# An eight-core attention and gate kernel: the first two gate units computed side by side, the last head's output kept whole

## The chip, the cores and the metric

The program runs on the 8 cores of one Trainium2 chip. Each core works alone on its share of the data, with no traffic to another. The time is that of the slowest core, in microseconds (us) on the device.

Names of the engines: PE is TensorE (matrix products), DVE is VectorE, ACT is ScalarE, POOL is GpSimd, and SP is the queue that issues the transfers.

## What is computed

Two layers on x of shape (4, 64, 64, 1024), batch, channel, f, t. The first is attention over t with 8 heads and a relative bias, the second a gate over t:

```python
def _gn(v, G=32, eps=1e-5):            # mean and variance over all but batch and group of t
    ...
    return ((g - m) / jnp.sqrt(s + eps)).reshape(v.shape)

xi = jnp.einsum('bcft,hc->bhft', x, w_in)           # on _gn(x)
qk = jnp.einsum('bct,dc->bdt', xr, w_qk)
sim = (jnp.einsum('bhnd,bhmd->bhnm', q, k) + bias) * scale
out = jnp.einsum('bhnm,bhmd->bhnd', softmax(sim), v)
x = x + jnp.einsum('bhft,ch->bcft', out, w_out)
...
gate = jax.nn.sigmoid(jnp.einsum('bcnd,ed->bcne', u, W) + b)   # u = _gn(x), over t
gated = u * gate
x = x + jnp.where(jnp.abs(gated) < threshold, 0.0, gated)
```

Two cores share a batch. Each does the attention of all heads and, of the output projection and the gate, half the columns (c, f), 2048 of them.

## The kernel before

**Stages.** Each engine runs a program of its own, written out in order, and waits on semaphores. First x is read and mixed into heads, with sums for the first norm. Then come eight heads of attention, each with 8 key tiles (TB = 8). Then the way into the gate, and the gate.

**Heads and rests.** A value wanted at more than 16 bits goes to PE as two 16-bit parts: a head (the rounded value) and a rest (value minus head). In an attention head, ACT takes the exponential and makes the head of the probabilities (L957). The rest is made by DVE (`p_rest`, L1276) for key tiles 0, 2, 4, 6, 7 and by POOL (`p_rest_pool`, L1034) for 1, 3, 5. `wait_rest` waits for the one who makes it.

**The last head's output.** `o_out` on DVE (L1282 to L1287) divides the sums in PSUM by the softmax's denominators and writes `of_head(h)`: the head's columns of `xrT`, which lie 8 words apart. For the moments of the second norm, DVE then multiplies this output by y of the last head (L1377, L1379; also 8 words apart in `yT`, where POOL's `share` adds the other heads' parts up), and adds up (L1380 to L1386). PE turns `xrT` round (L791, 16 transposes). ACT (L980) makes the head and DVE (`own_rest`, L1392) the rest of the turned output, for four quarters `cc` of 512 columns each. SP copies these parts into a stacked form for quarters 1 to 3 (L512). One PE product (L819) and a short DVE chain (`finish_norm`, L1197 to L1209) with a root by ACT (L982) give scale and shift of the second norm.

**Output projection and x1.** `outproj(cc, k)` is two products (L813 for quarter 0, L808 else) into one of three PSUM banks (4 to 6). `x1(cc, k)` on DVE (L1403) adds it to x. A block k is 128 values of t. It waits for the bank's reader three projections before.

**Into the gate's products.** `normalise` on ACT (L990) writes U, the normalised block. Its head is made by DVE (`head_part`, L1417), for quarter 0 and odd k by ACT (L994); its rest by POOL (`rest`, L1104), for quarter 0 and even k by DVE (L1427).

**The gate.** A unit is a quarter cc and an output block e: 8 blocks k, three products each (L840), into bank n % 4. There are 32 units, in the order of cc and then e, the last one in two halves (33 pieces). The pointwise loop runs one round per unit. ACT normalises block e of the next quarter and takes the sigmoid (L1008). DVE does x1 and the head of that block, multiplies U by the gate (L1441) and applies the threshold (L1443). ACT takes the absolute value between the two (L1013). POOL makes the rest of the block and adds x (L1116). SP stores the result (L520). Unit n also carries the projection for block e of the next quarter, in its middle. Unit n waits from 4 on for the sigmoid of unit n - 4.

`idle_products` (L564) are products whose result nobody reads.

Of the kernel before, what the change touches and what calls it, by code (L numbers as in the profile page):

```python
# [56 lines left out]
YBUFS = 4  # L57
UNITS = NCH * TB
# [60 lines left out]
def build(nc, x, x_own, weights, setup_weights, w_qk, W, C, out):  # L119
    ctx = ExitStack()  # L120
    with ctx:
# [193 lines left out]
        kn_rdy = sem("stacked_weights")  # L315
        on_ld = [sem(f"o_parts_stacked{cc}") for cc in range(1, NCH)]
# [60 lines left out]
        def wait_rest(eng, h, j):  # L377
            by_pool = sum(i in pool_rests(h) for i in range(j + 1))
            if j in pool_rests(h):
                eng.wait_ge(lo_pool, h * len(POOL_J) + by_pool)  # L380
            else:
                eng.wait_ge(lo_done, h * (TB - len(POOL_J)) + j + 1 - by_pool)

# [142 lines left out]
        def _(pe):  # L526
# [261 lines left out]
            pe.wait_ge(o_done, 2 * NH)  # L788
            for b in range(CB // 2):
                for k in range(TB):  # L790
                    mm = pe.transpose(bank(2 * b + k // 4)[:, (k % 4) * P:(k % 4 + 1) * P],  # L791
# [3 lines left out]
            def outproj(cc, k):  # L795
# [6 lines left out]
                if n >= 3:  # L802
                    pe.wait_ge(x1_done, n - 2)
                if cc:
                    if n == TB:
                        pe.wait_ge(kn_rdy, 3)
                    for r in range(2):
                        mm = pe.matmul(bank(4 + n % 3)[:, r * CH // 2:(r + 1) * CH // 2], oN[2 * (cc - 1) + r][:, k * P:(k + 1) * P],  # L808
# [3 lines left out]
                for l, part in enumerate((KH, KL)):  # L812
                    mm = pe.matmul(bank(4 + n % 3), oS[:, cc, k * P:(k + 1) * P], part[:, :, :].rearrange("p f c -> p (f c)"),  # L813
# [3 lines left out]
            idle_products(bank(5), 1)  # L817
            pe.wait_ge(mom_rdy, 2)
            pe.matmul(bank(7)[:, 0:2 * TB], gavg, mom[:, :, :].rearrange("p a k -> p (a k)"),  # L819
                      start=True, stop=True).then_inc(gm_rdy, 1)  # L820

            for k in range(TB):
                outproj(0, k)


            for n in range(PIECES):
                cc, e, a, z = piece(n)
                s = cc % 2
                if n >= 4:
                    pe.wait_ge(gate_rdy, n - 3)  # L830
                elif n % 2 == 0:

                    pe.wait_ge(os_lo, n + 2)
                for k in range(TB):
                    if k == TB // 2 and cc + 1 < NCH:
                        outproj(cc + 1, e)
# [8 lines left out]
        def _(act):  # L845
# [131 lines left out]
            for cc in range(NCH):  # L977
                rows = slice(64 * (cc % 2), 64 * (cc % 2) + 64)
                act.wait_ge(own_rdy, cc // 2 + 1)
                nc.scalar.activation(oS[rows, cc, :], pair(2 * (cc // 2))[rows, :], ACT.Copy).then_inc(os_hi, 1)  # L980
# [18 lines left out]
            for k in range(TB):  # L999
                normalise(0, k)  # L1000
            for n in range(PIECES):
                cc, e, a, z = piece(n)
                if cc + 1 < NCH:
                    normalise(cc + 1, e)
# [11 lines left out]
        def _(pool):  # L1016
# [19 lines left out]
            def share(h):  # L1036
# [5 lines left out]
                nc.gpsimd.tensor_tensor(last_y, last_y, ytmp, ALU.add).then_inc(y7_add, 1)  # L1042
# [8 lines left out]
            def head(prev, cur, nxt):  # L1051
                if nxt is None:
                    share(prev - 1)
                for j in pool_rests(cur):
                    p_rest_pool(cur, j)
# [64 lines left out]
        def _(dve):  # L1120
# [157 lines left out]
            def o_out(h):  # L1278
# [4 lines left out]
                dve.wait_ge(o_inv, h + 1)  # L1283
                for a in range(2):
# [103 lines left out]
            def own_rest(cc):  # L1388
# [3 lines left out]
                nc.vector.tensor_tensor(oS[rest, cc, :], pair(2 * (cc // 2))[rows, :], oS[rows, cc, :],  # L1392
# [4 lines left out]
            def x1(cc, k):  # L1397
# [5 lines left out]
                nc.vector.scalar_tensor_tensor(out=cols, in0=bank(4 + n % 3), scalar=1.0 / WO_UP, in1=cols,  # L1403
# [3 lines left out]
            step(nc.vector.scalar_tensor_tensor(out=gm[:, :, :], in0=bank(7)[:, 0:2 * TB].rearrange("p (a k) -> p a k", a=2),  # L1407
# [11 lines left out]
            for k in range(1, 4):  # L1419
                x1(0, k)  # L1420
                if k == 2:
                    own_rest(1)
            for k in range(TB):
# [4 lines left out]
                if k + 4 < TB:  # L1428
                    x1(0, k + 4)
# [79 lines left out]
```

## Time and profile before

| | us |
|---|---|
| median of 3 runs | 497.72 (496.19 to 497.95) |
| profiled execution | 498.6 |
| its span, slowest core (core 3) | 496.7 |
| spans of the other cores | 490.8 to 494.8 |
| PE busy on core 3 | 455.2 (92%) |
| DVE, ACT, POOL busy on core 3 | 358.4, 313.7, 189.2 |

All times of the trace are counted from the first instruction of their core. The spans of the eight cores differ by 6 us although all run the same program. On core 3 the last head ends near 303 us, and the gate's products run from 318 us to the end.

### The profile page before, as it was taken

The page shows a single profiled execution, that of the slowest core. Times are in us where ns is not written, and L with a number is a line of the kernel's source. Part 1 is how long each engine was busy: PE and PEld are TensorE (multiplying, and loading weights), DVE is VectorE, ACT ScalarE, POOL GpSimd, SP SyncE. Part 2 cuts the span into 40 slices and gives each one's busy share as a digit, 9 for nine tenths or more (in the row PEclk, how much of TensorE's full clock was granted, in tenths as well). Part 3 has the DMA queues.
Part 4 walks back from the last instruction along what each step waited for, and adds up shares of the span by engine and source line. Part 5 has one row for each costly group of instructions (what it writes and reads, how often), then busy time and mean ns, then how long its engine had stood idle before and what let it go on. Part 6 is the DMA issues. An engine that isn't in the chain of part 4 may idle for free.

```text
span 496.7 us, 9724 instructions; the slowest of 8 cores (490.8 to 496.7 us)
## 1 busy us (share of the span) xinstructions
PE 455.2 (92%) x3916; PEld 246.0 (50%) x3916; DVE 358.4 (72%) x543; ACT 313.7 (63%) x450; POOL 189.2 (38%) x143
## 2 busy tenths in 40 slices
PE   0789979879999999999999997799999999999995
PEld 0234346436565656565656565244444444444444
DVE  1397868998898989898989988976654444443234
ACT  2549856969798989888888876833434334332222
POOL 0000025525171818171817680324444434433222
PEclk9989989989999999999999999799999999999999
DMA  7999936000505141423020440131111111111111
GB/s 201 330 335 331 316 109 128 4 7 1 160 16 121 55 110 65 95 81 86 5 74 8 159 182 1 33 85 42 65 42 44 64 44 43 65 42 44 63 44 63
DMA packets 22844, 46.74 MB, mean 94 GB/s; under 512 B 8768, under 2 KB 11328, under 8 KB 21776
## 3 DMA queue, kind: packets, MB, share of 16 engines
q1 hardware_dynamic: 22800, 46.13, 30.4%
q8 instruction: 31, 0.51, 0.4%
q14 instruction: 13, 0.11, 0.1%
HBM read 34.93 MB, written 8.42 MB: 87 GB/s over the span
## 4 chain that ended last, share of the span: by engine, by line
PE 78%; DVE 15%; DMA 4%; issue 1%; ACT 1%; SPq 0%; DVEq 0%; ACTq 0%
PE ps L840 34%; PE ps L627 7%; DVE mxp L1259 5%; PE ps L656 4%; PE ps L696 4%; PE ps L697 4%; DVE area L1276 3%; PE ps L577 3%; PE ps L582 3%; PE ps L720 3%; PE ps L722 2%; DMA xT<-x 2%; PE ps L728 2%; PE ps L701 2%; DMA area<-area 2%; PE ps L545 2%
## 5 line engine op out<-in xcount | busy, mean ns | idle before, releaser
L840 PE MATMUL ps<-area,WH 128*128 128x512 f16 (+1 forms) x528 | 154.7, 376 | 0.0
L840 PE MATMUL ps<-area,WL 128*128 128x512 f16 (+1 forms) x264 | 99.2, 376 | 0.0
L1034 POOL TENSOR_TENSOR area<-area 128x1024 f16<-128x1024 f32 x25 | 54.3, 2173 | 87.4 <-ACT area L957 87.3
L1259 DVE TENSOR_REDUCE mxp<-ps 128x1 f32<-128x512 f32 x128 | 80.1, 679 | 3.3 <-PE ps L660 2.6
L840 PEld LDWEIGHTS ps<-area,WH 128*128 128x128 f16 x528 | 51.9, 98 | 55.5 <-issue 2.2
L957 ACT ACTIVATE area<-area 128x1024 f16<-128x1024 f32 x64 | 67.6, 1057 | 13.5 <-PE ps L728 12.2
L952 ACT ACTIVATE area<-ps 128x512 f32<-128x512 f32 x128 | 68.9, 588 | 8.7 <-PE ps L701 3.9
L1116 POOL TENSOR_TENSOR yT<-xrT,xT 128x512 f32<-128x512 f32 (+1 forms) x32 | 40.1, 1252 | 81.7 <-DVE xrT L1443 81.7
L1276 DVE TENSOR_TENSOR area<-area 128x1024 f16<-128x1024 f32 x39 | 60.1, 1542 | 8.9 <-ACT area L957 8.6
L1441 DVE TENSOR_TENSOR xrT<-area,yT 128x512 f32<-128x512 f32 (+1 forms) x33 | 30.7, 930 | 44.0 <-ACT yT L1008 43.3
L656 PE MATMUL ps<-area 112*128 112x512 f16 x128 | 47.2, 383 | 5.1 <-DVE area L1247 1.9
L990 ACT ACTIVATE area<-xT,nmr,rstd 128x512 f32<-128x512 f32 x32 | 25.7, 812 | 39.1 <-DVE xT L1403 39.0
L696 PE MATMUL ps<-area 112*128 112x512 f16 x128 | 49.1, 384 | 0.2
L697 PE MATMUL ps<-area 128*128 128x512 f16 x128 | 49.0, 383 | 0.0
L1104 POOL TENSOR_TENSOR area<-area 128x512 f16<-128x512 f32 x28 | 32.3, 1155 | 40.2 <-DVE area L1417 20.4
L1008 ACT ACTIVATE yT<-ps,small_weights 128x512 f32<-128x512 f32 (+1 forms) x33 | 22.2, 671 | 39.1 <-PE ps L840 39.0
L720 PE MATMUL ps<-area 128*128 128x65 f16 x512 | 40.9, 192 | 1.0 <-ACT area L957 0.5
L1013 ACT ACTIVATE xrT<-xrT 128x512 f32<-128x512 f32 (+1 forms) x33 | 20.4, 617 | 32.9 <-DVE xrT L1441 32.9
L722 PE MATMUL ps<-area 128*128 128x66 f16 x512 | 40.9, 194 | 0.0
L840 PEld LDWEIGHTS ps<-area,WL 128*128 128x128 f16 x264 | 26.0, 98 | 30.1 <-issue 1.1
L1443 DVE SCALAR_TENSOR_TENSOR xrT<-xrT,small_weights 128x512 f32<-128x512 f32 (+1 forms) x33 | 24.3, 736 | 22.6 <-ACT xrT L1013 22.6
L872 ACT ACTIVATE area<-xT 128x1024 f32<-128x1024 f32 x32 | 31.5, 1056 | 10.7 <-DMA xT<-x 10.7
(175 smaller groups left out, 785.3 us busy)
## 6 DMA issues: line engine op xcount, KB each, us to landing
xT<-x SPq DMA_DIRECT2D x16, 1024.0 KB, 15.2
xT<-x_own SPq DMA_DIRECT2D x8, 1024.0 KB, 6.8
out<-yT SPq DMA_DIRECT2D x31, 256.0 KB, 2.5
xT<-W SPq DMA_DIRECT2D x8, 512.0 KB, 4.7
WL<-w_qk SPq DMA_DIRECT2D x1, 1792.0 KB, 22.2
area<-bias_vectors SPq DMA_DIRECT2D x16, 96.0 KB, 3.4
area<-area SPq DMA_DIRECT2D x24, 64.0 KB, 2.3
area<-bias_vectors SPq DMA_DIRECT2D x16, 48.0 KB, 6.0
```

The lines of the kernel that those rows point to most:

```text
L656: mm = pe.matmul(MB, QA[s][0:KROWS, i * P:(i + 1) * P], KA[s][0:KROWS, half * CH:(half + 1) * CH], start=True, stop=True)
L696: pe.matmul(o, KA[s][0:KROWS, j * P:(j + 1) * P], QA[s][0:KROWS, cols], start=True, stop=False)
L697: mm = pe.matmul(o, KB[s][:, j * P:(j + 1) * P], QB[s][:, cols], start=False, stop=True)
L720: pe.matmul(otile(i, 0, NF + 1), Phi[j % 2][:, cols], V[s][:, j, 0:NF + 1], start=(j == 0 and i % 4 == 0), stop=False, skip_group_check=True)
L722: pe.matmul(otile(i, 0, OW), Phi[j % 2][:, cols], V[s][:, j, VHI:VW], start=False, stop=False, skip_group_check=True)
L840: mm = pe.matmul(bank(n % 4)[:, 0:z - a], wp[:, k, e * P:(e + 1) * P], gp[s][:, k, a:z], start=(k == 0 and l == 0), stop=(k == TB - 1 and ...
L952: nc.scalar.activation(P32[j % 2][:, half * CH:(half + 1) * CH], turn_bank(2 * j + half), ACT.Exp, scale=SCALE).then_inc(e_done, 1)
L957: nc.scalar.activation(Phi[j % 2], P32[j % 2], ACT.Copy).then_inc(hi_done, 1)
L1034: nc.gpsimd.tensor_tensor(Plo[j % 2], P32[j % 2], Phi[j % 2], ALU.subtract).then_inc(lo_pool, 1)
L1116: nc.gpsimd.tensor_tensor(Y[n % YBUFS][:, 0:z - a], gated[n % 2][:, 0:z - a], xT[:, e, cc * CH + a:cc * CH + z], ALU.add).then_inc(y_rdy, 1)
L1259: nc.vector.tensor_reduce(mxp[:, i, half:half + 1], MB, AX.X, ALU.max).then_inc(m_free, 1)
L1276: nc.vector.tensor_tensor(Plo[j % 2], P32[j % 2], Phi[j % 2], ALU.subtract).then_inc(lo_done, 1)
```

## The change

- PE computes units 0 and 1 side by side, in banks 0 and 1: as soon as block k of quarter 0 has its head, four products are issued (two for each unit), and when its rest is there, two more. The projections of quarter 0 are issued between them, two ahead, into banks 4 and 5. Before, all eight projections came first, then unit 0, then unit 1.
- The projections of quarter 1 for blocks 0 to 3 are in unit 2, and from unit 3 on each unit carries the one for the next block. The pointwise loop's x1, normalise, head and rest run one block further ahead.
- The turned output lies in banks 2, 3 and 6, 7. ACT makes the own heads of quarters 2 and 3 after the eight blocks of quarter 0, and DVE their rests after it too; before, all four heads came ahead of the root.
- The last head's output is written by DVE to `yo`, a tile in one piece, and ACT copies it to its columns of `xrT`; PE's transposes wait for that copy. The last y goes to `ytmp`, in one piece too. The sums are made from these two.
- There are six more idle products on PE: 2 before the norm's product in place of 1, then 1 before and 4 after the first two projections.
- In head 0, POOL waits for DVE's rest of key tile 0 before it makes that of key tile 1.

The diff, cut to its core:

```diff
+        o7_out = sem("last_output_scaled")
+        o7_done = sem("last_output_in_place")
...
+        OWN_PAIR = (2, 6)
+        def wait_u_head(eng, k):
+            if k % 2 == 0:
+                eng.wait_ge(gh_rdy, k // 2 + 1)
+            else:
+                eng.wait_ge(gh_act, k // 2 + 1)
+        def out_bank(n):
+            return bank(4 + n % 2) if n < TB else bank(4 + n % 3)
...
-            pe.wait_ge(o_done, 2 * NH)
+            pe.wait_ge(o7_done, 2)
             for b in range(CB // 2):
                 for k in range(TB):
-                    mm = pe.transpose(bank(2 * b + k // 4)[:, (k % 4) * P:(k % 4 + 1) * P],
+                    mm = pe.transpose(bank(OWN_PAIR[b] + k // 4)[:, (k % 4) * P:(k % 4 + 1) * P],
                                       xrT[:, k, b * P:(b + 1) * P], ident)
                 mm.then_inc(own_rdy, 1)
...
+                if n == TB:
+                    pe.wait_ge(os_lo, NCH)
+                if n >= TB:
                     pe.wait_ge(x1_done, n - 2)
+                elif n >= 2:
+                    pe.wait_ge(x1_done, n - 1)
...
-            idle_products(bank(5), 1)
+            idle_products(bank(5), 2)
             pe.wait_ge(mom_rdy, 2)
-            pe.matmul(bank(7)[:, 0:2 * TB], gavg, mom[:, :, :].rearrange("p a k -> p (a k)"),
+            pe.matmul(bank(0)[:, 0:2 * TB], gavg, mom[:, :, :].rearrange("p a k -> p (a k)"),
                       start=True, stop=True).then_inc(gm_rdy, 1)
-            for k in range(TB):
-                outproj(0, k)
-            for n in range(PIECES):
+            idle_products(bank(1), 1)
+            outproj(0, 0)
+            outproj(0, 1)
+            idle_products(bank(1), 4)
+            def first_units(k, l, wp, gp):
+                for e in range(FIRST):
+                    mm = pe.matmul(bank(e), wp[:, k, e * P:(e + 1) * P], gp[0][:, k, :],
+                                   start=(k == 0 and l == 0), stop=(k == TB - 1 and l == 2))
+                    if k == TB - 1 and l == 2:
+                        mm.then_inc(mm_rdy, 1)
+            for k in range(TB + 1):
+                if k + 2 < TB:
+                    outproj(0, k + 2)
+                if k < TB:
+                    wait_u_head(pe, k)
+                    first_units(k, 0, WH, GH)
+                    first_units(k, 1, WL, GH)
+                if k:
+                    wait_u_rest(pe, 0, k - 1)
+                    first_units(k - 1, 2, WH, GL)
+            for n in range(FIRST, PIECES):
                 cc, e, a, z = piece(n)
                 s = cc % 2
                 if n >= 4:
                     pe.wait_ge(gate_rdy, n - 3)
-                elif n % 2 == 0:
-                    pe.wait_ge(os_lo, n + 2)
+                elif n == 2:
+                    pe.wait_ge(os_lo, 2)
                 for k in range(TB):
-                    if k == TB // 2 and cc + 1 < NCH:
-                        outproj(cc + 1, e)
+                    if n == FIRST and k >= TB - 2 - FIRST:
+                        outproj(1, k - TB + 2 + FIRST)
+                    elif k == TB // 2 and FIRST < n < UNITS - TB - 1:
+                        outproj((n + 1) // TB + 1, (n + 1) % TB)
...
             load_table(ACT.Sqrt)
-            for cc in range(NCH):
+            for a in range(2):
+                tiles = slice(4 * a, 4 * a + 4)
+                act.wait_ge(o7_out, a + 1)
+                nc.scalar.activation(of_head(NH - 1)[:, tiles, :], yo[:, tiles, :], ACT.Copy).then_inc(o7_done, 1)
+            def own_head(cc):
                 rows = slice(64 * (cc % 2), 64 * (cc % 2) + 64)
                 act.wait_ge(own_rdy, cc // 2 + 1)
-                nc.scalar.activation(oS[rows, cc, :], pair(2 * (cc // 2))[rows, :], ACT.Copy).then_inc(os_hi, 1)
+                nc.scalar.activation(oS[rows, cc, :], pair(OWN_PAIR[cc // 2])[rows, :], ACT.Copy).then_inc(os_hi, 1)
+            own_head(0)
+            own_head(1)
...
+            own_head(2)
+            own_head(3)
+            normalise(1, 0)
             for n in range(PIECES):
                 cc, e, a, z = piece(n)
-                if cc + 1 < NCH:
-                    normalise(cc + 1, e)
+                if n + 1 < UNITS - TB:
+                    normalise((n + 1) // TB + 1, (n + 1) % TB)
...
-                nc.gpsimd.tensor_tensor(last_y, last_y, ytmp, ALU.add).then_inc(y7_add, 1)
+                nc.gpsimd.tensor_tensor(last_y if h < NH - 2 else ytmp, last_y, ytmp, ALU.add).then_inc(y7_add, 1)
...
+                    if cur == 0 and j == POOL_J[0]:
+                        wait_rest(pool, 0, 0)
                     p_rest_pool(cur, j)
...
+            rest(1, 0)
             for n in range(PIECES - 1):
                 cc, e, a, z = piece(n)
-                if cc + 1 < NCH:
-                    rest(cc + 1, e)
+                if n + 1 < UNITS - TB:
+                    rest((n + 1) // TB + 1, (n + 1) % TB)
...
+                if h == NH - 1:
+                    dve.wait_ge(yo_sum, NH - 1)
+                    nc.vector.tensor_tensor(so[:, :, h].rearrange("p (a q) -> p a q", a=2), both[:, :, :, NF], inv, ALU.mult)
+                    for a in range(2):
+                        tiles = slice(4 * a, 4 * a + 4)
+                        nc.vector.tensor_tensor(yo[:, tiles, :], both[:, a, :, 0:NF],
+                                                inv[:, a].unsqueeze(2).to_broadcast((P, 4, NF)), ALU.mult).then_inc(o7_out, 1)
+                    return
...
-            o7 = of_head(NH - 1)
-            dve.wait_ge(o_done, 2 * NH)
+            o7 = yo
+            dve.wait_ge(o7_out, 2)
             dve.wait_ge(y7_add, NH - 1)
-            step(nc.vector.scalar_tensor_tensor(out=last7[:, 0], in0=o7, scalar=GL7[:, NH - 1:NH], in1=head_of(yT, NH - 1),
+            step(nc.vector.scalar_tensor_tensor(out=last7[:, 0], in0=o7, scalar=GL7[:, NH - 1:NH], in1=ytmp,
...
-            for k in range(1, 4):
-                x1(0, k)
-                if k == 2:
-                    own_rest(1)
+            x1(0, 1)
             for k in range(TB):
                 if k % 2 == 0:
                     head_part(0, k)
                     dve.wait_ge(gh_rdy, k // 2 + 1)
                     nc.vector.tensor_tensor(GL[0][:, k, :], U[0][:, k, :], GH[0][:, k, :], ALU.subtract).then_inc(gl_dve, 1)
-                if k + 4 < TB:
-                    x1(0, k + 4)
+                if k + 2 < TB:
+                    x1(0, k + 2)
+                if k == 4:
+                    own_rest(1)
             for cc in range(2, NCH):
                 own_rest(cc)
+            x1(1, 0)
+            head_part(1, 0)
             for n in range(PIECES):
                 cc, e, a, z = piece(n)
-                if cc + 1 < NCH:
-                    x1(cc + 1, e)
-                    head_part(cc + 1, e)
+                if n + 1 < UNITS - TB:
+                    x1((n + 1) // TB + 1, (n + 1) % TB)
+                    head_part((n + 1) // TB + 1, (n + 1) % TB)
```

## Rows read from the trace of the kernel before

**Rows 1.** Spans and mean granted clock of the cores 0, 3 and 6.
```profile
core 0: 492.7 us, clock 0.975
core 3: 496.7 us, clock 0.979
core 6: 494.8 us, clock 0.986
```

**Rows 2.** Chain of waits, core 3, last head to gate: start us, us, what.
```profile
303.10 0.22 DVE osum L1282
...
304.57 1.21 DVE area L1377
...
305.80 1.11 DVE area L1379
...
308.11 1.22 DVE wqkH L1392
...
318.02 5.03 PE ps L840 x12
323.05 0.22 PE ps L808 x2
323.27 5.18 PE ps L840 x24
```

**Rows 3.** Timeline, core 3, same stretch: start us, us, engine, operation.
```profile
302.90 1.53 PE L564 MATMUL ps<-pack 128*128 128x384 f32 x4
...
305.72 3.10 ACT L980 ACTIVATE wqkH<-ps 64x1024 f16<-64x1024 f32 x3 [2.87 <-PE ps L791]
...
311.88 1.50 ACT L990 ACTIVATE area<-xT,nmr,rstd 128x512 f32<-128x512 f32 x2
...
321.81 1.53 DVE L1427 TENSOR_TENSOR area<-area 128x512 f16<-128x512 f32 x1
```

**Rows 4.** Groups by line and shape, core 3: busy us, mean ns, idle before.
```profile
L1443 DVE SCALAR_TENSOR_TENSOR xrT<-xrT,small_weights 128x512 f32<-128x512 f32 x31 | 23.3, 752 | 21.6 <-ACT xrT L1013 21.6
...
L1417 DVE CAST area<-area 128x512 f16<-128x512 f32 x28 | 12.9, 460 | 21.2 <-ACT area L990 21.2
...
L1287 DVE TENSOR_TENSOR xrT<-ps,osum 128x256 f32<-128x256 f32 x16 | 8.9, 610 | 0.0
...
L937 ACT ACTIVATE area<-xrT,GL 128x512 f32<-128x512 f32 x7 | 8.5, 1210 | 0.0
```

**Rows 5.** Core 3 in stretches of 1 us: PE to POOL, granted clock, DMA.
```profile
318.00:319.00 1.00, 1.00 (x4) 0.29 (x2) 0.99 (x2) 1.00 (x2) 0.00 (x0) 0.50 0.43 107
```

**Rows 6.** Timeline, core 3, second and third units of the gate.
```profile
331.03 0.68 DVE L1403 SCALAR_TENSOR_TENSOR xT<-ps,xT 128x512 f32<-128x512 f32 x1
...
333.10 1.15 POOL L1104 TENSOR_TENSOR area<-area 128x512 f16<-128x512 f32 x1 [0.64 <-DVE area L1417]
333.17 1.63 DVE L1441 TENSOR_TENSOR xrT<-area,yT 128x512 f32<-128x512 f32 x1
...
336.17 0.68 DVE L1403 SCALAR_TENSOR_TENSOR xT<-ps,xT 128x512 f32<-128x512 f32 x1
```

**Rows 7.** Timelines, start of head 0: core 3, then below it core 0.
```profile
103.59 2.13 POOL L1034 TENSOR_TENSOR area<-area 128x1024 f16<-128x1024 f32 x1 [3.39 <-ACT area L957]
...
104.20 2.60 DVE L1276 TENSOR_TENSOR area<-area 128x1024 f16<-128x1024 f32 x1
...
104.54 1.23 DVE L1276 TENSOR_TENSOR area<-area 128x1024 f16<-128x1024 f32 x1
104.58 3.17 POOL L1034 TENSOR_TENSOR area<-area 128x1024 f16<-128x1024 f32 x1 [4.05 <-ACT area L957]
```

**Rows 8.** Core 3, one stretch as in rows 5; core 0, timeline and chain.
```profile
108.00:109.00 1.00, 1.00 (x5) 0.45 (x3) 1.00 (x3) 1.00 (x2) 0.00 (x0) 0.50 0.07 16
...
299.97 0.21 DVE L1282 RECIPROCAL osum<-ps 128x8 f32<-128x8 f32 x1 [0.51 <-PE ps L728]
...
324.54 5.18 PE ps L840 x24
```

More of the change, by code:

```diff
@@ L57 @@
 YBUFS = 4
+FIRST = 2
 UNITS = NCH * TB
@@ L801, in outproj @@
                     pe.wait_ge(on_ld[cc - 1], 6 * 16)
-                if n >= 3:
+                if n == TB:
+                    pe.wait_ge(os_lo, NCH)
+                if n >= TB:
                     pe.wait_ge(x1_done, n - 2)
+                elif n >= 2:
+                    pe.wait_ge(x1_done, n - 1)
                 if cc:
@@ L807, in outproj @@
                     for r in range(2):
-                        mm = pe.matmul(bank(4 + n % 3)[:, r * CH // 2:(r + 1) * CH // 2], oN[2 * (cc - 1) + r][:, k * P:(k + 1) * P],
+                        mm = pe.matmul(out_bank(n)[:, r * CH // 2:(r + 1) * CH // 2], oN[2 * (cc - 1) + r][:, k * P:(k + 1) * P],
                                        KN[:, :, :].rearrange("p f c -> p (f c)"), start=True, stop=True)
@@ L812, in outproj @@
                 for l, part in enumerate((KH, KL)):
-                    mm = pe.matmul(bank(4 + n % 3), oS[:, cc, k * P:(k + 1) * P], part[:, :, :].rearrange("p f c -> p (f c)"),
+                    mm = pe.matmul(out_bank(n), oS[:, cc, k * P:(k + 1) * P], part[:, :, :].rearrange("p f c -> p (f c)"),
                                    start=l == 0, stop=l == 1)
                 mm.then_inc(op_rdy, 1)
-            idle_products(bank(5), 1)
+            idle_products(bank(5), 2)
             pe.wait_ge(mom_rdy, 2)
-            pe.matmul(bank(7)[:, 0:2 * TB], gavg, mom[:, :, :].rearrange("p a k -> p (a k)"),
+            pe.matmul(bank(0)[:, 0:2 * TB], gavg, mom[:, :, :].rearrange("p a k -> p (a k)"),
                       start=True, stop=True).then_inc(gm_rdy, 1)
-            for k in range(TB):
-                outproj(0, k)
-            for n in range(PIECES):
+            idle_products(bank(1), 1)
[19 more added lines that the diff above has]
+            for n in range(FIRST, PIECES):
                 cc, e, a, z = piece(n)
@@ L1391, in own_rest @@
                 dve.wait_ge(os_hi, cc + 1)
-                nc.vector.tensor_tensor(oS[rest, cc, :], pair(2 * (cc // 2))[rows, :], oS[rows, cc, :],
+                nc.vector.tensor_tensor(oS[rest, cc, :], pair(OWN_PAIR[cc // 2])[rows, :], oS[rows, cc, :],
                                         ALU.subtract).then_inc(os_lo, 1)
@@ L1402, in x1 @@
                 dve.wait_ge(op_rdy, n + 1)
-                nc.vector.scalar_tensor_tensor(out=cols, in0=bank(4 + n % 3), scalar=1.0 / WO_UP, in1=cols,
+                nc.vector.scalar_tensor_tensor(out=cols, in0=out_bank(n), scalar=1.0 / WO_UP, in1=cols,
                                                op0=ALU.mult, op1=ALU.add).then_inc(x1_done, 1)
             dve.wait_ge(gm_rdy, 2)
-            step(nc.vector.scalar_tensor_tensor(out=gm[:, :, :], in0=bank(7)[:, 0:2 * TB].rearrange("p (a k) -> p a k", a=2),
+            step(nc.vector.scalar_tensor_tensor(out=gm[:, :, :], in0=bank(0)[:, 0:2 * TB].rearrange("p (a k) -> p a k", a=2),
                                                 scalar=1.0 / TOK, in1=first[:, :, :], op0=ALU.mult, op1=ALU.add))
```

## The prediction

> **What bounds the kernel now.** I read the clocks and spans of all cores first [rows 1]: the granted clock is nearly full everywhere, but core 3, which sets the time, ends 4 us behind core 0. Busy shares say nothing of where an engine waits, so the chain of waits comes next. From 323.27 us until PE's last product the chain is PE alone: 24 products in 5.18 us, 0.216 us each, and 0.22 us for an output projection between them [rows 2]. That stretch, 31 whole units and two halves, has no idle time to win. What can be won lies ahead of it: from 303.10 the chain runs through DVE for some 15 us (the last head's output, the sums, the first own rest, the group norm, the first normalised blocks), and PE stands by. The first unit then takes 5.03 us for 12 products [rows 2], twice the pace, since the granted clock is at 0.50, its lower level of 1.2 GHz [rows 5]. Unit 1 ends 2.59 us after the 323.27 + 5.18 + 0.22 of the second projection in it, so at 331.27. Elsewhere only head 0 matters, where POOL and DVE meet [rows 7].
>
> **The last head's output.** DVE now writes both halves to `yo`, whole, and reads it and `ytmp` in place of two tiles with a step of 8 words. The two halves took 0.61 us each for 256 words [rows 4]; half of a 512-word operation out of PSUM (0.68, [rows 6]) is 0.34. Bounds 0.34 to 0.61; I take 0.40, as width is the nearer row, and a merged small one saves a little: 0.35 saved in all. The two products of 1.21 and 1.11 us [rows 2] become like the contiguous one of 0.752 [rows 4] and a plain one of the same width, 0.69: 0.9 saved, between 0 and 1.0. The sums come 1.2 us earlier, at 306.85 instead of 308.08. POOL's last share writes to `ytmp`, long before: nothing. But PE's 16 transposes, which began when DVE's second half ended, at 304.57 [rows 2], now wait for two copies by ACT. Each half of such a copy is bounded by half of 0.8 (a plain pass of ACT, two in 1.50 us, [rows 3]) and half of 1.21 (one with stepped reads, [rows 4]), 0.4 to 0.6; the second can start once DVE's second half is there at 304.2. Transposes at 304.9, 0.3 later (0 to 0.7). ACT's first own head began at 305.72 and takes 1.03 (three in 3.10, [rows 3]); it now ends near 307.1, after the sums. The first own rest on DVE, at 308.11 before [rows 2], so starts at 307.15: 0.95 us gained out of 1.2, because the new copy ends last.
>
> **From there to the first product.** The chain to the norm is unchanged. ACT used to do four own heads ahead of the root; it does two, and the other two move behind the eight first blocks, where their readers (os_lo 3 and 4) are wanted only in unit 2. ACT's first normalisation moves from 311.88 [rows 3] to 310.95. Block 0 takes 0.8, and DVE's head of it 0.46 [rows 3, 4]: PE can start units 0 and 1 at 312.3, with block 0 alone, not at 317.8 with all eight projections done. The change also puts six more idle products on PE. Four take 1.53 us at full clock [rows 3]; the four between the second and the third projection end near 310.9 and the third projection is read at 311.5, both ahead of 312.3. At half clock they would end at 312.5 and cost about 1 us, part of rival 1.
>
> **Two units side by side.** The PE work is 48 products at 0.216 and six projections of two, at the same pace: 10.4 + 2.6 = 13.0 us. Beside it DVE has seven of 0.69, four heads of 0.46, four rests of 0.69 and an own rest of 1.22, about 10.5 us. Each projection is two steps ahead of its use, so the round of 0.43 (PE), 0.69 (DVE), 0.8 twice (ACT) is 2.7 to 3.0 us against two PE steps of 2 x 1.73. It fits with little to spare. By hand, block by block, PE waits 0.2 us. Cover that can fail: POOL makes four rests of 1.15 us, and a DVE rest beside one took 1.53 instead of 0.69 [rows 3]. If all four fall on DVE, up to 3 us. Unit 1 would end at 312.3 + 13.0 + 0.2 = 325.5 (up to 328.5).
>
> **What is handed on.** By then the before had two projections of quarter 1 done: 0.43 us still due. And the pointwise loop is now late. Its first projection of quarter 1 sits in unit 2, 2.6 us behind unit 1's end; projection 0.4, x1 0.69, normalise 0.8, head 0.46 and the second projection's wait bring the loop's first round to 5.0 us behind it. When late, a round takes 5.14 us, as POOL's rest blocks the gate's product (1.63 us for a 0.69 one) [rows 6]; PE's unit takes 5.40. Unit 8 needs the last rest of quarter 1, from round 6: 5.0 + 6 x 5.14 + 3.2 (x1 to POOL's end, [rows 6]) = 39.1 us after unit 1. PE gets there after 6.06 (unit 2, four projections) + 5 x 5.40 + 4.76 = 37.8. So **a new wait of 1.2 us in unit 8** (0 to 2). Unit 16 by the same count has 2 us to spare.
>
> Core 3: 331.27 - 325.5 - 0.43 - 1.2 = **4.1 us**. Core 0 lost less to the clock: its unit 1 ends at 324.54 + 2.59 = 327.13, 27.2 us after its reciprocal [rows 8]; after the change 22.4: 4.8 - 1.6 = **3.1 us**.
>
> **The wait in head 0.** POOL's first rest (j = 1) now waits for DVE's of j = 0. On core 3 POOL began 0.6 us ahead and DVE took 2.60; on core 0 DVE was first and took 1.23, POOL 3.17 [rows 7]. On five of the eight cores (1, 2, 3, 6, 7; core 3's row stands for them) DVE took 2.6. ACT's next exponential and PE wait for DVE there, nobody for POOL before two blocks later: 1.37 us off the path on those five, nothing on the others (0 if POOL's end, 0.6 us later, is what counts). The Trainium skill's page "SBUF — State Buffer", section "Who interferes with whom", says a DVE operation with two SBUF inputs and a GpSimd one that reads SBUF exclude each other, and that the first to start blocks the other. Both rows agree. The same rule speaks against the change in the two-unit stretch, where four POOL rests run beside DVE's; by it, with POOL first each time, the time would be that of rival 3. Core 3 lost 2.1 us more than core 0 from there to the last reciprocal (106.80 to 303.10 against 105.77 to 299.97), with its clock at 0.50 right after that stall [rows 7, 8]. I take it that this fall goes with the stall before it.
>
> **Sum by core.** Core 0: 492.7 - 3.1 = 489.6. Core 3: 496.7 - 4.1 - 1.4 - 2.1 = 489.1. Core 6: 494.8 - 3.1 - 1.4 = 490.3, the slowest. The profiled execution took 498.6, 1.9 over its span, and lay 0.9 above the median of 497.7: 490.3 + 1.9 - 0.9 = **491.3 us**, 6.4 less than before.
>
> **Rivals.** (1) The clock falls in the two-unit stretch, or before it. For: in the before it did so while PE was served one projection at a time. Against: PE has hardly a gap there now. As in [rows 5], some 6 us at half pace cost 3 more: 494.3. (2) The gain in head 0 is not had, or other cores hide it: without the 1.4 core 6 ends at 491.7, and without its 3.5 core 3 at 492.6: 492.7 to 493.6. (3) Two units side by side are bound by the round through three engines, with DVE blocked by each POOL rest: 3 us, 494.3. With (1) together 497.3, no change. (4) **Slower:** the late loop's round is not 5.14. If POOL's addition of y (1.27 us) also shuts DVE out once in a round, the round is about 5.8; it decides from 5.40 on, where PE's own unit ends. Then unit 8 waits 5.2 us, and units 16 and 24 some 3 each, 11.8 in place of 1.2: 491.3 + 10.6 = 502. Against: the same order of the same operations gave 5.14 in a row four times [rows 6], with the y addition beside x1, which reads PSUM. (5) The first copy of ACT is slow and the transposes set the sums: 1 us at most, in the range.
>
> **Chances.** Forecast 0.55; (1) 0.14; (2) 0.12; (3) 0.08; (1) with (3) 0.05; (4) 0.06. For the forecast the unknown sizes give 489 to 493 (unit 8's wait, the head-0 loss of each core, the strided copies). The range for 8 in 10 takes in (1) to (3): 488.8 to 495.2. A measurement here can tell 0.5%, 2.5 us. Faster by more than that (under 495.2): 0.84; within: 0.09; slower: 0.07.
>
> **What would show it.** Granted clock 1.00 from 303 to 326. Unit 1 ending 22.4 us after the last reciprocal. The transposes 0.3 us later after it, the first own rest 0.95 earlier. A wait of PE for POOL's rest at the first products of unit 8's last blocks, 1.2 us, and nothing at unit 16. All DVE rests of head 0's j = 0 at 1.23 us. The forecast is wrong if PE waits round by round in the units (rival 4), or for x1 in the two-unit stretch.

## The result, and the profile after

| | before | after |
|---|---|---|
| median of nine executions each | 497.94 us | 494.26 us |
| ratio, 95% interval | | 0.992 (0.9898 to 0.9942) |
| profiled execution, its slowest span | 498.6, 496.7 (core 3) | 494.26, 492.3 (core 1) |
| median core's span, profiled execution | 492.5 | 488.5 |

The kernel became faster by 0.8%, 4.0 us of 497.7. The forecast was 491.3, 6.4 us less. The direction and the range hold; the size is 2.4 us too large. (The ratio leaves out executions in which one die or both ran at a lower clock; the plain medians, 3.7 us apart here, and the times given for the experiments don't.)

Spans and granted clocks of cores 0, 1, 3 and 6, kernel after, beside [rows 1]:

```profile
core 0: 488.0 us, clock 0.993
core 1: 492.3 us, clock 0.980
...
core 3: 489.0 us, clock 0.985
...
core 6: 489.0 us, clock 0.985
```

Core 3 came out at 489.0 (489.1 forecast), though by luck, as the part on the sum by core shows. Core 0 gained 4.7 us where 3.1 were forecast (2.8 of them behind the reciprocal), and now core 1 is the slow one, 3.3 us behind the next.

Chain of waits, kernel after, core 1, from the last head to unit 2; L1466 is x1, L1480 the head of a block, L1455 an own rest (start us, us, what), beside [rows 2]:

```profile
302.55 0.22 DVE osum L1337
...
302.87 0.42 DVE area L1344
...
303.32 1.15 ACT xrT L1021 x2
...
304.51 1.97 PE ps L807 x16
306.48 1.29 PE ps L580 x4
307.77 0.13 PE ps L839 x2
307.90 0.74 PE ps L580 x2
308.64 0.86 PE ps L833 x4
309.50 2.58 PE ps L580 x8
...
312.51 0.86 PE ps L849 x4
...
317.30 0.69 DVE xT L1466
...
319.75 1.23 DVE wqkH L1455
...
321.69 0.34 DVE area L1480
...
322.08 3.19 PE ps L849 x14
325.28 2.59 PE ps L881 x12
```

The chain lay on DVE for some 15 us before; here it lies mostly on PE, except for 4.7 us of DVE's work within the two-unit stage (317.30 to 322.04). L580 are the idle products, L833 the projections of quarter 0, L849 the products of units 0 and 1. The first gate product (L849) starts 9.8 us after the reciprocal (312.35 by PE's own timeline), and the two units are done at 325.28, 22.7 after it. In the kernel before it was 27.2 on core 0. The idle products stand in the chain three times, which the forecast had excluded.

Timeline of the same core: the sums on DVE, then the first own rest, x1, the idle products and the first normalised block, beside [rows 3]:

```profile
303.65 0.75 DVE L1440 SCALAR_TENSOR_TENSOR area<-area,GL 128x512 f32<-128x512 f32 x1
304.44 0.69 DVE L1442 TENSOR_TENSOR area<-area 128x512 f32<-128x512 f32 x1
...
306.69 1.22 DVE L1455 TENSOR_TENSOR wqkH<-ps,wqkH 64x1024 f16<-64x1024 f32 x1 [0.38 <-ACT wqkH L1026]
...
309.18 0.69 DVE L1466 SCALAR_TENSOR_TENSOR xT<-ps,xT 128x512 f32<-128x512 f32 x1 [0.38 <-PE ps L833]
309.34 2.74 PE L580 MATMUL ps<-pack 128*128 128x384 f32 x8
...
310.81 1.52 ACT L1039 ACTIVATE area<-xT,nmr,rstd 128x512 f32<-128x512 f32 x2 [0.26 <-DVE nmr L1264]
```

Granted clock (the column before the last two), same core, stretches of 4 us in the two-unit stage, beside [rows 5]:

```profile
311.00:315.00 4.00, 4.00 (x19) 1.86 (x18) 3.22 (x7) 3.29 (x5) 1.16 (x1) 1.00 0.00 0
315.00:319.00 4.00, 4.00 (x20) 1.78 (x19) 2.93 (x5) 2.89 (x5) 1.16 (x1) 1.00 0.01 4
319.00:323.00 4.00, 3.92 (x19) 1.61 (x18) 3.66 (x6) 2.63 (x4) 1.16 (x1) 1.00 0.10 25
```

PE loses 0.3 us here in all: from its first gate product on, 58 products stand 0.216 us apart but for one place. Its clock stays at 1.00 on all eight cores from the reciprocal to the last gate product. Waits of PE in the whole gate (us in total, times, longest), and below them two rounds of the pointwise loop, beside [rows 6]:

```profile
PE ps L881 <- POOL area L1158: 1.1, 1, 1.1
```

```profile
335.19 0.68 DVE L1466 SCALAR_TENSOR_TENSOR xT<-ps,xT 128x512 f32<-128x512 f32 x1
...
337.26 1.16 POOL L1158 TENSOR_TENSOR area<-area 128x512 f16<-128x512 f32 x1 [0.64 <-DVE area L1480]
337.33 1.63 DVE L1505 TENSOR_TENSOR xrT<-area,yT 128x512 f32<-128x512 f32 x1
...
340.33 0.68 DVE L1466 SCALAR_TENSOR_TENSOR xT<-ps,xT 128x512 f32<-128x512 f32 x1
```

The round is 5.14 us, and there is one wait of 1.1 us, in unit 8. After it PE runs without a wait to its last product, 184.75 us after the reciprocal on all eight cores. Before, this distance was 187.5 on five cores, 187.7 and 188.0 on two, 188.5 on core 3.

Start of head 0 on core 3, beside [rows 7]: POOL waits, and DVE's rest takes 1.22 in place of 2.60.

```profile
104.09 1.22 DVE L1331 TENSOR_TENSOR area<-area 128x1024 f16<-128x1024 f32 x1
...
105.40 2.13 POOL L1086 TENSOR_TENSOR area<-area 128x1024 f16<-128x1024 f32 x1 [5.30 <-DVE area L1331]
```

### The profile page after: what moved, and what is told of

It reads as the page before. It is cut to its first block, busy times and chain, and to the rows that moved or that the text cites. A ratio compares the mean times of both kernels' runs of the same rounds, so it can differ in the third digit from the quotient of the medians.

```text
span 492.3 us, 9751 instructions; the slowest of 8 cores (487.2 to 492.3 us)
## 1 busy us (share of the span) xinstructions
PE 457.2 (93%) x3928; PEld 248.0 (50%) x3928; DVE 368.1 (75%) x542; ACT 313.8 (64%) x452; POOL 189.6 (39%) x143
## 4 chain that ended last, share of the span: by engine, by line
PE 70%; DVE 17%; ACT 5%; DMA 4%; issue 2%; POOL 0%; SPq 0%; DVEq 0%; ACTq 0%; POOLq 0%
PE ps L881 25%; PE ps L643 7%; DVE mxp L1314 5%; DVE area L1331 4%; PE ps L672 4%; PE ps L593 4%; PE ps L712 3%; PE ps L713 3%; PE ps L598 3%; PE ps L580 3%; PE ps L736 2%; PE ps L738 2%; DMA xT<-x 2%; DVE xrT L1505 2%; PE ps L744 2%
## 5 line engine op out<-in xcount | busy, mean ns | idle before, releaser
L881 PE MATMUL ps<-area,WH 128*128 128x512 f16 (+1 forms) x496 | 143.3, 372 | 1.1 <-POOL area L1158 1.1
L881 PE MATMUL ps<-area,WL 128*128 128x512 f16 (+1 forms) x248 | 92.2, 372 | 0.0
L998 ACT ACTIVATE area<-area 128x1024 f16<-128x1024 f32 x64 | 67.7, 1057 | 12.7 <-PE ps L744 11.3
L881 PEld LDWEIGHTS ps<-area,WH 128*128 128x128 f16 x496 | 48.3, 98 | 51.7 <-POOL area L1158 1.6
L1331 DVE TENSOR_TENSOR area<-area 128x1024 f16<-128x1024 f32 x39 | 58.4, 1501 | 9.8 <-ACT area L998 9.6
L1505 DVE TENSOR_TENSOR xrT<-area,yT 128x512 f32<-128x512 f32 (+1 forms) x33 | 45.3, 1371 | 23.3 <-ACT yT L1060 20.0
L881 PEld LDWEIGHTS ps<-area,WL 128*128 128x128 f16 x248 | 24.2, 98 | 27.6
L643 PE MATMUL ps<-area,wqkH 128*128 128x512 f16 x128 | 38.1, 379 | 0.0
```

Source lines behind the costliest of these rows:

```text
L643: mm = pe.matmul(out_bank, wp[:, k, h * P:(h + 1) * P], xs[:, k, half * CH:(half + 1) * CH], start=(k == 0 and l == 0), stop=(k == CB - 1 ...
L881: mm = pe.matmul(bank(n % 4)[:, 0:z - a], wp[:, k, e * P:(e + 1) * P], gp[s][:, k, a:z], start=(k == 0 and l == 0), stop=(k == TB - 1 and ...
L998: nc.scalar.activation(Phi[j % 2], P32[j % 2], ACT.Copy).then_inc(hi_done, 1)
L1331: nc.vector.tensor_tensor(Plo[j % 2], P32[j % 2], Phi[j % 2], ALU.subtract).then_inc(lo_done, 1)
L1505: nc.vector.tensor_tensor(g, U[cc % 2][:, e, a:z], gate[n % 2][:, 0:z - a], ALU.mult).then_inc(gd_rdy, 1)
```

## How the experiments are read

The device time is that of the slowest core, and which core that is changes. In 53 executions of the kernel before, each of the eight was the slowest, between 3 and 11 times, and the means of the eight spans agree within 0.7 us. The slowest lies 3.4 us behind the median core on average (its excess), the device time 1.9 behind the slowest. So beside the ratio each experiment has two finer marks: the mean over its executions of the **median core's** span, and, in its profile, the **distance** from the last reciprocal to the last gate product, equal to 0.1 us on all cores that nothing holds up there; where one number is given, it is theirs. The kernel before has 492.1 and 187.5; the one after 488.45 and 184.75. The four runs from "The added idle products taken out" on were made on a chip on which the kernel before stood at 493.6, and the changed kernel was not run there, so they are compared with it by the distance alone.

## Experiments: one part at a time

**Without the wait in head 0.**

```diff
-                    if cur == 0 and j == POOL_J[0]:
-                        wait_rest(pool, 0, 0)
```

> The changed kernel without POOL's new wait in head 0; all else as changed. Theory: on cores where POOL is ready first, its rest of key tile 1 starts ahead of DVE's rest of key tile 0, which then takes 2.6 us in place of 1.23, and these cores end 1.4 us later (about 489.8 us in place of 488.4); cores where DVE is first stay the same. The slowest core moves by 0 to 1.4 us, so a time of 494 to 495.5. Rival (POOL's end is what counts, not DVE's): every DVE rest may take 2.6 us and no core ends later than in the changed kernel.

Measured: 494.27 us, ratio 0.9946 (0.9921 to 0.9971), median core 489.6, 1.1 above the changed kernel. Core 3, start of head 0:

```profile
103.21 2.12 POOL L1086 TENSOR_TENSOR area<-area 128x1024 f16<-128x1024 f32 x1 [3.39 <-ACT area L998]
103.82 2.59 DVE L1329 TENSOR_TENSOR area<-area 128x1024 f16<-128x1024 f32 x1
```

POOL was first on seven of eight cores. There DVE took 2.6 to 3.0 us, and from the start of that rest to the last reciprocal it was 196.5 us on four of them and 196.9 to 197.3 on the other three; on core 6, where DVE was first, 1.23 and 195.1. The 1.4 us reach the end.

**The wait alone, in the kernel before.**

```diff
                 for j in pool_rests(cur):
+                    if cur == 0 and j == POOL_J[0]:
+                        wait_rest(pool, 0, 0)
                     p_rest_pool(cur, j)
```

> The kernel before with POOL's wait in head 0 alone. Theory: every core's first DVE rest takes 1.23 us and the way from its start to the last reciprocal is 195.1 us on all cores without a disturbance (196.5 before on the five where POOL was first); median core 491.5 instead of 492.5, the time 0.5 to 1.5 us less than before, 496.5 to 497.5. Rival: the slow core's loss of 3.5 us hangs on this stall and goes with it; then the time is 3 us less, near 495, and no core ends over 2 us behind the median.

Measured: 495.33 us, ratio 0.9963 (0.9931 to 0.9995), median core 491.1, so 1.0 gained. The slowest core still lay 2.55 us behind the median one. So the excess did not go with the stall, and the rival fell.

**The last head's output in one piece, in the kernel before** (with ACT's copy; the rest as before).

```diff
+            for a in range(2):
+                tiles = slice(4 * a, 4 * a + 4)
+                act.wait_ge(o7_out, a + 1)
+                nc.scalar.activation(of_head(NH - 1)[:, tiles, :], yo[:, tiles, :], ACT.Copy).then_inc(o7_done, 1)
             for cc in range(NCH):
```

> The kernel before with the last head's output and last y whole, and ACT's copy into place, alone. Theory: the sums come 1.2 us earlier after the last reciprocal (3.75 us instead of 4.98), the transposes 0.5 later (1.96 instead of 1.49), the first own rest 0.87 earlier (4.14 instead of 5.01) as it waits for ACT's head. What follows shifts by the same, but all four own heads stay ahead of the root on ACT, which then start 0.5 later than before: the root waits for them, so the first normalised block comes only 0 to 0.4 earlier, and the time is within 0.5 us of before. Rival: the 0.87 us comes through whole.

Measured: 498.26 us, ratio 0.9984 (0.9956 to 1.0013), median core 492.1: nothing. The chain on core 1 says why:

```profile
300.94 1.15 ACT xrT L982 x2
...
302.13 1.11 PE ps L793 x8
...
303.26 1.02 ACT wqkH L986
...
304.30 1.02 ACT wqkH L986
...
305.35 1.02 ACT wqkH L986
...
306.39 0.68 ACT wqkH L986
...
307.43 0.22 ACT tiny L988
```

The first own rest comes 0.85 us earlier (4.15 after the reciprocal, 5.00 before), but the root stands on ACT behind the new copies and all four own heads, and the first normalisation comes 0.14 us later than before (distance 187.6 at best, for 187.5). By this row the whole output can be worth something only with the two own heads moved; moving them alone was not tried.

**One unit ahead in place of two** (`FIRST = 1`).

```diff
-FIRST = 2
+FIRST = 1
```

> The changed kernel with one unit in place of two in the first stage; unit 1 follows whole. Theory: PE is then served block by block at the pace of DVE and ACT, some 1.5 us a block, so unit 0 alone ends about when both do now, less 1 to 2 us (20.6 to 22 us after the last reciprocal), and unit 1 takes 5.2 + 0.6 us more: 3.5 to 5 us on every core, 497.5 to 499 us. With PE idle half the time, the granted clock may fall to 0.50 there, which adds up to 3. Rival: PE's own work sets the stage and the order is free; then unit 0 ends 5 us earlier and nothing is lost.

Measured: 496.32 us, ratio 0.9984 (0.9956 to 1.0013), median core 491.0, distance 187.3, 2.6 us over two units. (On cores 4 and 7 it was 188.6, with the clock at 0.50 from 20 to 24 us after the reciprocal.) This is less than the 3.5 to 5 expected: three projections are done by the end of unit 1, and the wait in unit 8 is gone. Of the 2.75 us that the change gains behind the last reciprocal, the other parts by themselves keep only 0.2; what two abreast would gain without them was not tried.

**Idle products between the projections, in the kernel before**, to keep the clock up.

```diff
             for k in range(TB):
                 outproj(0, k)
+                if 3 <= k < TB - 1:
+                    idle_products(bank(7)[:, P:4 * P], 1)
```

> The kernel before with one idle product behind each of the projections 3 to 6 of quarter 0, where PE waits for x1; the order of the units is not touched. It asks what the clock alone is worth. Theory: the fall to 0.50 ahead of the first unit goes on most cores, and with it 1.7 us on the cores that had one such fall there: last gate product 185.8 to 186.0 us after the last reciprocal in place of 187.5. So 1.6 of the 2.75 us that the change gains in this stretch would be the clock, the rest the order. Rival: the stretch ahead is still too thin, the clock falls as before and 187.5 stays.

Measured: 498.69 us, ratio 0.9994 (0.9968 to 1.0019), median core 492.1, distance 187.5. A miss. The clock did stay up on six of the eight cores (on cores 0 and 2 it fell once, from 7 to 10 us after the reciprocal); core 4, one stretch of 2 us, kernel before and then this one (busy us of PE, PEld, DVE, ACT, POOL, granted clock, DMA):

```profile
312.00:314.00 2.00, 2.00 (x6) 0.78 (x7) 1.97 (x4) 2.00 (x3) 0.69 (x1) 0.56 0.42 101
```

```profile
312.00:314.00 2.00, 1.62 (x8) 0.70 (x8) 1.97 (x4) 1.64 (x3) 1.09 (x1) 1.00 0.40 98
```

But PE now ran ahead into waits for DVE. PE's waits for DVE's rests on core 4 from 298 to 330, and DVE's last rest of quarter 0 with the products that wait for it; below them the same rest in the kernel before:

```profile
PE ps L842 <- DVE area L1429: 1.5, 2, 1.0
```

```profile
317.20 1.54 DVE L1429 TENSOR_TENSOR area<-area 128x512 f16<-128x512 f32 x1
...
318.80 0.60 PE L842 MATMUL ps<-area,WH 128*128 128x512 f16 x2 [0.44 <-DVE area L1429]
```

```profile
316.81 1.54 DVE L1427 TENSOR_TENSOR area<-area 128x512 f16<-128x512 f32 x1
```

In the kernel before, DVE's column is as full (1.97 of each 2 us), and that rest ends 20.2 us after the reciprocal in both kernels (318.35 with the reciprocal at 298.13; 318.74 with it at 298.51). At half clock PE reached it just in time. So where the clock falls as on core 4, from 7.3 to 10.7 and from 14.1 to 17.5 us after the reciprocal, the half clock cost nothing. It cost 0.2 to 1.0 us on the three cores (5, 2, 3) where it lasted 6.8 us without a break, and the more the later it began (11.3, 11.8 and 12.9 us after the reciprocal). How many cores lose by it differs between executions: in the run with the wait alone, where this stretch is the same, it was six of eight, 0.2 to 0.7 us, one of them by a fall as early as 6.4 us after the reciprocal (core 2 here lost 0.2 in the same way). On the mean of eight cores the distance is 187.7 and 187.8 in these two profiles and 187.5 here. So the full clock by itself is worth some 0.2 to 0.3 us on the mean, not the 1.6 expected.

## Experiments: what the change itself lost

**The added idle products taken out.**

```diff
-            idle_products(bank(5), 2)
+            idle_products(bank(5), 1)
...
-            idle_products(bank(1), 1)
             outproj(0, 0)
             outproj(0, 1)
-            idle_products(bank(1), 4)
```

> The changed kernel without its six added idle products: one ahead of the norm's product as before, none around the first projections. Theory: the first block then comes 0.4 us sooner (first normalisation 7.9 us after the last reciprocal instead of 8.26, since the idle product ahead of the first projection no longer holds up x1), but PE has a gap of 2.8 us ahead of the first units and on most cores the granted clock falls to 0.50 in the two-unit stretch, which costs 1.7 to 3 us there: median core 489.5 to 491 in place of 488.45. Rival: the clock stays at 1.00 as PE's work before and after is dense enough, and the median core ends 0.4 to 0.6 us sooner, near 487.9.

Measured: 493.25 us, ratio 0.989 (0.9856 to 0.9925), median core 489.7. First normalisation 7.91 us after the reciprocal (8.27 with them), as the theory had it. Distance 184.2 on six cores, but 185.9 and 185.7 on two, where PE paused ahead of the two units and the clock fell, not on most cores as expected. Core 2, the lower level in the column before the last two:

```profile
308.00:310.00 2.00, 1.08 (x5) 0.45 (x6) 1.58 (x4) 1.81 (x3) 0.11 (x1) 0.90 0.00 0
310.00:312.00 2.00, 2.00 (x6) 0.72 (x5) 1.12 (x3) 1.02 (x2) 1.05 (x1) 0.50 0.00 0
```

**Fewer of them: none ahead of the first projection, three behind the second.**

```diff
-            idle_products(bank(1), 1)
             outproj(0, 0)
             outproj(0, 1)
-            idle_products(bank(1), 4)
+            idle_products(bank(1), 3)
```

> The changed kernel without the idle product ahead of the first projection, and with three instead of four behind the second. Theory: x1 of block 0 is no longer held up by PE (0.38 us), first normalisation at 7.9 us after the last reciprocal, and the third projection no longer comes last behind idle products (eight of their instructions take 2.58 us, six 1.94): unit 1 ends 0.4 to 0.6 us sooner, 22.0 to 22.2 us after the reciprocal, the clock stays at 1.00: median core 488.0. Rival: one of the two gaps is enough to let the clock fall, as in the run without any; then 489.5 or more.

Measured: 493.2 us, ratio 0.9868 (0.9838 to 0.9899), median core 488.9, distance 184.2 on all eight with the clock at 1.00. So the two idle calls left out here cost the changed kernel 0.55 us on every core, and the four that stay spare what two cores in eight lost in the profile of the run before (1.5 and 1.7 us).

**Products of the rests one block later, in output block 0 of each quarter.**

```diff
+                if e == 0:
+                    for k in range(TB + 1):
...
+                        if k:
+                            wait_u_rest(pe, cc, k - 1)
+                            mm = pe.matmul(bank(n % 4), WH[:, k - 1, e * P:(e + 1) * P], GL[s][:, k - 1, :],
+                                           start=False, stop=k == TB)
```

> The changed kernel; in the first unit of quarters 1 to 3 PE takes the products of a block's head first and those with its rest one block later, as in the first two units. Theory: unit 8's wait of 1.1 us for POOL's last rest shrinks to 0.2 to 0.4, since that rest is needed 1 us later, and the head is there 1.2 us before the rest; nothing takes its place, as PE sets the rest of the stage: 0.7 to 0.9 us less on every core, median 487.65. Rival: the loop being late is what counts and the wait comes back at unit 9 or 16: median core 488.4 as before.

Measured: 494.72 us, ratio 0.9906 (0.9873 to 0.9939), median core 489.1. The wait in unit 8 shrinks from 1.1 to 0.4 us, as expected, but the distance only by 0.4, to 184.33, where 0.7 to 0.9 were expected. Where the other 0.3 went stays open.

**This and fewer idle products together.** No edit beyond those two.

> Both edits together: rests one block later in the first unit of a quarter, and less idle products. Theory: the two gains lie in different stretches and add up: 1.1 to 1.4 us, median core 487.2, time near 492.5 against 493.7 of the changed kernel. Rival: unit 1's earlier end only lengthens the wait at unit 8 (the loop's first round hangs on a projection within unit 2, so it should move along), and the sum is that of one edit, 487.65.

Measured: 493.54 us, ratio 0.988 (0.9844 to 0.9916), median core 488.6, distance 183.75: the two add up to 1.0 (1.1 to 1.4 expected).

**The changed kernel once more**, for a partner on the chip of the next two.

> The changed kernel again, nothing edited, to stand beside the next three on one chip. Theory: last gate product 184.75 us after the last reciprocal on every core; the slowest core ends 2.5 to 3.5 us behind the median core, as in the kernel before, since what holds a core back (the clock at 0.50 near 70 and 100 us, late copies in the heads) lies ahead of the changed part. Time 0.8 to 1.1% under before. Rival: the slow cores go with the head-0 stall and the excess shrinks to under 2 us.

Measured: 501.95 us, ratio 0.9908 (0.9874 to 0.9941), median core 488.0, its slowest 2.55 us behind it.

**Quarter 1's rests made by DVE, not POOL.**

```diff
                 nc.vector.tensor_copy(GH[cc % 2][:, k, :], U[cc % 2][:, k, :]).then_inc(gh_rdy, 1)
+                if cc == 1:
+                    dve.wait_ge(gh_rdy, TB // 2 + k + 1)
+                    nc.vector.tensor_tensor(GL[1][:, k, :], U[1][:, k, :], GH[1][:, k, :], ALU.subtract).then_inc(gl_dve, 1)
```

> The changed kernel; the rests of quarter 1 are made by DVE right behind their heads, not by POOL. Theory: the late loop's round is 5.14 us because POOL's rest keeps DVE from the gate's product (1.64 us for 0.69). With the rest on DVE (0.69) the product runs in 0.69 and the round is 4.6 to 4.7, so the last rest of quarter 1 is there 2 us before PE needs it: unit 8's wait of 1.1 goes to 0, last gate product at 183.7. Rival: the round hangs on the chain ACT and DVE form anyway; DVE's extra 0.69 then makes it 5.8 and unit 8 waits 4 us or more, last gate product near 188.

Measured: 491.47 us, ratio 0.9888 (0.9865 to 0.9912), median core 486.8, 1.3 below the changed kernel beside it. A round, core 0:

```profile
335.44 0.68 DVE L1467 SCALAR_TENSOR_TENSOR xT<-ps,xT 128x512 f32<-128x512 f32 x1
...
337.47 0.69 DVE L1484 TENSOR_TENSOR area<-area 128x512 f16<-128x512 f32 x1
338.08 0.68 DVE L1509 TENSOR_TENSOR xrT<-area,yT 128x512 f32<-128x512 f32 x1
...
340.13 0.68 DVE L1467 SCALAR_TENSOR_TENSOR xT<-ps,xT 128x512 f32<-128x512 f32 x1
```

DVE does one operation more, and its round is 0.45 us shorter (4.69 for 5.14): the gate's product is back at 0.68 us. The loop catches up before unit 8 and the wait there is gone; the distance is 183.53.

**This and fewer idle products together**, the best kernel of the study.

> The same with the idle products of the earlier run: none ahead of the first projection, three behind the second. Theory: the two add up, last gate product 183.15 us after the last reciprocal, 1.6 us less than the changed kernel on every core, time 1.1 to 1.5% under before. Rival: as for the run before it, or the clock falls and it is 184.8.

Measured: 491.32 us, ratio 0.987 (0.9848 to 0.9892), median core 486.35, 5.8 below the kernel before beside it and 1.7 below the changed one; distance 182.97. By device time alone the interval overlaps the changed kernel's; by the median core and the distance (1.8 us less on all eight) it is faster.

## Why the forecast was right and where it failed

**The last head's output.** Right. Transposes 0.48 us later after the reciprocal (forecast 0.3, bounds 0 to 0.7), the first own rest 0.86 earlier (forecast 0.95), held by ACT's copy as argued. Rival 5 fell: half a copy took 0.57 us.

**From there to the first product.** Too early: the first normalisation gained 0.5 us, not 0.93, and the two units start at 9.8, not 9.2. The step that failed is "Four take 1.53 us": the row of [rows 3] with x4 counts four instructions, two for each call. Four calls are eight instructions and 2.74 us. The idle call ahead of the first projection holds up block 0's x1 as well (0.36 us of the normalisation: without it 7.91). By the two experiments the error is 0.55 us at the end.

**Two units side by side.** Right in the mechanism: PE lost 0.3 us (forecast 0.2). The end, 22.7 us after the reciprocal for 22.4, is as near as it is partly by luck. The start was 0.6 us late, but the sum counts six projections behind the first gate product where one of the six, 0.43 us, stands ahead of it (311.92 on core 1), so the stage took 12.9 us for 13.2. Rivals 1 and 3 fell: the clock stayed at 1.00, and the stage was not long. The experiment with one unit gives 2.6 us to the order. That the clock slowed the first unit of the kernel before holds for core 3, where it cost 1.0 us, but not for the five cores of that profile on which DVE's last rest set the unit's end and the clock cost nothing.

**What is handed on.** Right: a wait of 1.1 us in unit 8 (forecast 1.2), none in unit 16, the round 5.14. Rival 4 (round 5.8) fell. The mechanism, POOL's rest shutting out DVE's product, was shown by moving the rests: product 1.63 to 0.68, wait 1.1 to none. The Trainium skill's page "SBUF — State Buffer", section "Who interferes with whom", has an operation of DVE with two SBUF inputs excluded by a GpSimd one that reads SBUF, for its whole length if that one started first. This case's trace agrees: 1.63 against 0.68 here, and 2.59 against 1.22 in head 0. In all, the stage behind the reciprocal gave 2.75 us for 3.1.

**The wait in head 0.** Right: 1.37 us where POOL had been first, 1.0 to 1.1 in the median core. So the first half of rival 2, that this gain is not had, fell.

**Sum by core.** This step made the error. The two gains, 2.75 + 1.0, give the median core 3.75; it gained 3.65 (492.1 to 488.45). The forecast read the same two gains as 3.1 and 1.4, which gives core 6 its 4.5. The other 1.9 us of the 6.4 are the distance from core 3 to core 6 in one execution. The forecast took core 3's further 2.1 us as caused by the stall in head 0, let core 6 become the slowest at 490.3, and so assumed that the cores would lie closer together afterwards. They do not: other cores hide the gain, which is the second half of rival 2, and 0.992 of 497.7, which is 493.7, lies at the upper end of that rival's 492.7 to 493.6.

Core 3 lost those 2.1 us (and core 6 0.9, against core 0 with the stall taken off) between head 0's start and the last reciprocal in that execution. Of the 24 cores with a stall in head 0 in four profiled executions, only this one had the clock fall right behind it. So no run supports that the stall brings the fall, and that core 3 reached its forecast was luck: its losses did not come again in the execution profiled after. There core 1 lost 1.8 us more than core 3, with no stall in head 0. Waits of PE on it in the heads (us in total, times, longest):

```profile
PE ps L672 <- DMA area<-area: 2.3, 2, 1.3
```

and the same view of the kernel before, core 3:

```profile
PE ps L656 <- DMA area<-area: 1.7, 2, 1.1
```

Core 6 has 1.7 us there too, core 0 has 0.6. These are copies of 64 KB that land late, on another core each time. The 14 profiles of this study settle how much of the loss in the heads they make. On 107 of their cores the clock stayed at 1.00 from head 0's first rest to the last reciprocal. The 65 of them on which PE waited for no copy took 193.9 us from the end of that rest, within 0.1. The others took up to 2.3 us more, the longer the waits (up to 2.9 us) the more. So wherever the clock stays up, the loss in the heads goes with late copies: 1.2 us on core 6 before. Core 3 waited as long for them as core 6 and lost 1.2 us more, with 3.4 us at a clock of 0.50; that the clock made this second part fits the time at half pace (1.7 us at most), but no run shows it apart.

The slowest core stays some 3 us behind the median one, whatever the kernel: 3.4 before, 3.0 after, 2.6 with the wait alone, between 1.9 and 3.9 in all groups of runs. Late copies in the heads are not all of it: on core 1 after, head 0's first rest starts at 105.63, on the others at 102.06 to 104.09. What holds a core back ahead of head 0, and why a copy is late on one core and not on another, was not tried and stays open.

## What to carry to other kernels

When the metric is the slowest of several like cores, sum up the change on the median core and add the usual excess; a loss that one core shows in one execution is not part of the kernel until it returns. Count instructions per call before pricing filler work, and check what stands behind it in its queue. Before the low clock of an engine is blamed for a stage, look whether another engine's last piece ends the stage at the same moment anyway.

## What the hardware showed that was not expected

- Half the clock for 6.8 of 10.2 us cost nothing on cores where DVE was the bound, and keeping it up moved PE's time into waits. For 6.8 us without a break it cost 0.2 to 1.0 us in the kernel before, the more the later it fell.
- The loss in the heads that moves from core to core goes with PE's waits for late copies of 64 KB: within 0.1 us of none on the 65 cores without such a wait, up to 2.3 us on those with one.
- Giving DVE one more operation per round (0.69 us) shortened its round by 0.45 us, since POOL's own of 1.16 us had kept DVE out.
- ACT's copy into columns 8 words apart took 0.57 us for 128x256, inside the bounds of 0.4 to 0.6; DVE's write of the same size without a step took 0.42 in the chain (forecast 0.40), where the stepped one took 0.61 [rows 4].
